# An adaLN transformer block on 8 cores: first stage reordered, loads and sums spread, roundings shared

## The chip, the cores and the metric

The kernel runs on all 8 cores of one Trainium2 chip. Each core computes half of the tokens (1024 of 2048) of one of four batch entries; the cores do not talk to one another. The time is that of the slowest core, in microseconds (us) on the device.

## What is computed

One layer over x of 4 x 2048 x 2048 in fp32, with a vector c per batch entry:

```
mod = silu(c) @ wmod  -> sa, ca, ga, sb, cb, gb     (each 2048 wide; |ga|, |gb| at least 0.25)
h = layernorm(x) * (1 + ca) + sa
x = x + ga * attention(h)          16 heads of 128, rotary embedding on the first 64, then wo
h = layernorm(x) * (1 + cb) + sb
x = x + gb * ffn(h)                ffn: silu(bitlinear(h, w1)) * bitlinear(h, w2), then bitlinear(., w3)
bitlinear(x, w): rmsnorm, then x rounded to 8 bits by its row maximum,
                 w rounded to -1, 0, 1 by the mean of |w| over the whole matrix
```

w1, w2 and w3 are 2048 x 8192 each. Their mean of |w| must be known before the first product with them.

## The kernel before

Five engines run programs of their own, written out by hand and tied by semaphores; each works its list in order. SyncE (SP) issues the plain loads and stores, GpSimd (POOL) those that turn fp32 weights into bf16, and it rotates K and Q. SP's and POOL's loads are two queues on the same 16 DMA engines.

**First stage** (lines 288 to 308, 499 to 600, 907 to 981, 1080 to 1200). TensorE makes the modulation columns `modc` from eight weights `mring` of 2 MB (bf16) each, loaded through a ring of four by POOL (L420). VectorE makes cosine and sine tables in four quarters (L524 to L556) from the positions `rp`, one half of which is loaded at a time into one buffer; SP asks for the second half (L297) after the first four x tiles. Then VectorE normalises x tile by tile, `ln_stats` (L574 to L588): four statistics, their mean, a square root on ScalarE (L927), a reciprocal, and the scaled tile `xh`. TensorE transposes four tiles at a time (`ln_transpose`, L1096), ScalarE and VectorE share the evictions into `h_sb` (L934, L563). For each of the four groups of 512 tokens, TensorE then makes four V tiles (L1112), transposes the next group, and makes K and, in the first two groups, Q of head 0 (L1119). POOL rotates each K and Q in five instructions (`rotate`, L452 to L461).

**Units** (u = 0 to 127: 16 heads of 8 blocks of 128 queries). TensorE makes the scores (L1169), VectorE takes the row maximum (L658), ScalarE the exponential (L991), VectorE normalises (L670); one unit later TensorE transposes the weights (L1179) and VectorE copies them (L648). Beside these each unit has up to two items from a table, `unit_items`, which is the planner of this stage: projections of later heads (16 matmuls of 512 columns), a product with V for two units ("a", L1133), or a modulation row ("m0", "m1"). TensorE's order in a unit is scores, first item, transposes of the unit before, second item. The absolute sums of w1 and w2 (256 tiles of 128 x 1024) go beside this: two per unit, the even ones on ScalarE (L983), the odd ones on VectorE (L653), through a ring of four buffers `absr` that SP fills (L305). POOL loads the next four heads' wv in one DMA (`load_wv`, L437) at u = 0, 32 and 64; two of the four chunks of wo at u = 104 and two after the last projection (`load_wo`, L440). SP reloads the attention output y in one DMA at u = 122 (L336).

**Output projection and second norm** (L689 to L761, L1003 to L1031, L1200 to L1234), then the **feed-forward products** (64 rounds, L785 to L828, L1045 to L1063, L1252): per tile of w1 or w2, ScalarE scales and adds a constant that rounds (`round_w`), VectorE subtracts it and clips to -1, 0, 1 (`make_tern`, two halves and one minimum), TensorE multiplies, and `gate_mult` forms h (`hff`).

**Last stage** (L834 to L888, L1069, L1265 to L1289). The row maxima of |h| are transposed and broadcast to `sbc`. For each of the first 16 tiles of w3, VectorE rounds four blocks of h (`quant3`: a product, L854, and a rounding, L857), then makes the ternary weights of the tile two further on; TensorE's tile j needs the blocks 4j to 4j + 3. 48 more tiles follow without rounding, and `finish` (L883, L888) adds the result to x every 16 tiles. SP loads the gate vector `gbb` (L383) after the last feed-forward product and ahead of the first tile of w3.

Of the kernel before, what the change touches and what calls it, by code (L numbers as in the profile page):

```python
# [8 lines left out]
F32 = mybir.dt.float32  # L9
BF16 = mybir.dt.bfloat16  # L10
AF = mybir.ActivationFunctionType
ALU = mybir.AluOpType
# [24 lines left out]
def unit_items(u):  # L37

    h, i = u // 8, u % 8
    if h < 12:  # L40
# [3 lines left out]
        place = {0: (0, 1), 1: ("a", 2), 2: (3, "m0"), 3: ("a", 4),  # L44
                 4: (5, 6), 5: ("a", 7), 6: (8, "m1"), 7: ("a", 9)}[i]
    elif h < 15:
        p = [("K", h + 1, t) for t in range(4)] + [("Q", h + 1, t) for t in range(2)]
        place = {0: (0, None), 1: ("a", 1), 2: (2, "m0"), 3: ("a", None),
                 4: (3, None), 5: ("a", 4), 6: (5, "m1"), 7: ("a", None)}[i]
    else:  # L50
        p = []
        place = {0: (None, None), 1: ("a", None), 2: ("m0", None), 3: ("a", None),
                 4: (None, None), 5: ("a", None), 6: ("m1", None), 7: ("a", None)}[i]
# [14 lines left out]
for tg in range(4):  # L68
    ITEMS += [("V", 0, 4 * tg + t) for t in range(4)]
    ITEMS.append(("K", 0, tg))  # L70
    if tg < 2:
        ITEMS.append(("Q", 0, tg))
for u in range(NU):
# [30 lines left out]
NABS = 128  # L104


def build(nc):
# [66 lines left out]
    xrg = sb("xrg", [128, 4 * 2048], F32, 149)  # L174
    xh03 = sb("xh03", [128, 4 * 2048], BF16, 97)
# [4 lines left out]
    rp = sb("rp", [64, 1024], F32, 93)  # L180
# [22 lines left out]
    qt3 = sb("qt3", [128, 2 * 1024], F32, 137)  # L203
# [36 lines left out]
    v_bd, v_qt, v_q3, v_acc, v_out = sem("v_bd"), sem("v_qt"), sem("v_q3"), sem("v_acc"), sem("v_out")  # L240
    a_rope, a_silu, a_std, a_ln, a_exp = (
# [45 lines left out]
    def sync_program(e):  # L287
# [3 lines left out]
        e.dma_start(out=rp[:, :],  # L291
                    in_=pos_d[0:1, 0:1024].broadcast_to((64, 1024))).then_inc(ld_small, 16)
        for t in range(4):
            e.dma_start(out=part(xrg, t, 2048),
                        in_=x_d[t * 128:(t + 1) * 128, :]).then_inc(x_ld[t], 16)
        e.wait_ge(v_rope, 12)
        e.dma_start(out=rp[:, :],  # L297
                    in_=pos_d[0:1, 1024:2048].broadcast_to((64, 1024))).then_inc(ld_small, 16)
        for t in range(4, 16):
            e.wait_ge(v_xh, t - 3)  # L300
# [10 lines left out]
        for u in range(NU):  # L311
            for n in (2 * u + 4, 2 * u + 5):
                if n < 256:
                    e.wait_ge((a_abs, v_abs)[n % 2], (n - 4) // 2 + 1)
                    load_abs(n)
# [12 lines left out]
            if u == 122:  # L328
# [3 lines left out]
                            in_=row_d[0:1, :].broadcast_to((128, D))).then_inc(ga_ld, 16)  # L332
                e.wait_ge(pe_g, LAST_PROJ)
                e.wait_ge(y_st[0], 16 * 30)
# [1028 lines left out]
```

## Time and profile before

| | |
|---|---|
| three runs | 2941.4, 3141.0, 3170.9 us; median 3141.0 |
| profiled execution | 2935.9 us; span of its slowest core 2934.4 us |
| busy: TensorE, VectorE, ScalarE, GpSimd | 2451.0, 1963.5, 1348.5, 793.7 us |
| first scores; first maximum of unit 96; of unit 127 | 280; 1050.9; 1333.2 us |
| feed-forward products | 1509 to 2395 us |
| tiles of w3 | 2435 to 2926 us |

In the rows below PE is TensorE's matmuls, PEld its weight loads, DVE VectorE, ACT ScalarE, SPq and POOLq the engines' own queues of instructions, and L12 is line 12 of the kernel. A timeline row gives the start, the duration, the engine, the line and operation, output and input, how many instructions are merged in the row, and in brackets how long the engine stood idle before it and what ended that. The clock is the share of full speed that TensorE was granted, and the DMA share the mean busy share of the 16 DMA engines. A row of a group gives, behind the bar, the busy time, the mean of one instruction, and the idle time before them.

### The profile page before, as it was taken

How to read it: one execution, taken by the hardware profiler on the slowest of the kernel's cores; microseconds unless marked ns; L12 is line 12 of the kernel's file. 1: busy time of each engine (PE TensorE's matmuls, PEld its weight loads, DVE VectorE, ACT ScalarE, POOL GpSimd, SP SyncE). 2: the span in 40 equal slices, each digit the busy share in tenths (PEclk: the TensorE clock that was granted, in tenths of full speed). 3: DMA queues.
4: the chain of work that ended last, by engine and by line, in shares of the span. 5: the costliest groups of instructions: out<-in, count | busy, mean ns of one | idle time of the engine just before them, and what ended most of it. 6: DMA issues, size and time to landing. Idle time of an engine off the chain costs nothing.

```text
span 2934.4 us, 40655 instructions; the slowest of 8 cores (2913.5 to 2934.4 us)
## 1 busy us (share of the span) xinstructions
PE 2451.0 (84%) x13740; PEld 1237.2 (42%) x14000; DVE 1963.5 (67%) x2367; ACT 1348.5 (46%) x1635; POOL 793.7 (27%) x661
## 2 busy tenths in 40 slices
PE   0177889899989985737969999999999967799998
PEld 0143455455545543424434444444444433344443
DVE  2563777677767775756967777777777758954243
ACT  0032445455444543432566666666666642233432
POOL 1013566555556644600002222222222210000000
PEclk9989999999999997978979999999999988999999
DMA  9952777877776778693347667677666653364663
GB/s 180 193 159 56 192 191 183 205 190 200 188 194 185 194 202 197 184 243 129 115 168 234 222 231 233 224 232 226 226 235 227 227 172 115 108 194 136 222 205 111
DMA packets 152461, 552.25 MB, mean 188 GB/s; under 512 B 16944, under 2 KB 24752, under 8 KB 145600
## 3 DMA queue, kind: packets, MB, share of 16 engines
q1 hardware_dynamic: 136128, 465.73, 47.6%
q0 software_dynamic: 16128, 83.89, 17.2%
q8 instruction: 115, 1.88, 0.3%
q14 instruction: 90, 0.74, 0.1%
HBM read 612.71 MB, written 20.74 MB: 216 GB/s over the span
## 4 chain that ended last, share of the span: by engine, by line
PE 53%; DVE 22%; issue 11%; DMA 8%; ACT 2%; another core or an unknown queue 1%; POOL 1%; SPq 1%; DVEq 1%; ACTq 0%; POOLq 0%
PE PA L1252 15%; PE PC L1252 7%; PE PB L1252 7%; PE PC L1119 7%; DVE nm L658 6%; DMA absr<-w 5%; PE PA L1289 4%; PE PC L1112 3%; DVE qt L854 2%; DVE ptr L648 2%; PE PA L1169 2%; PE PC L1289 2%; PE PB L1289 2%; DMA wld<-w 1%
## 5 line engine op out<-in xcount | busy, mean ns | idle before, releaser
L785 DVE TENSOR_SCALAR tern<-wld 128x1024 bf16<-128x1024 f32 x384 | 373.4, 994 | 426.9 <-ACT wld L1045 317.4
L1045 ACT ACTIVATE wld<-wld,cst,rws 128x1024 f32<-128x1024 f32 x384 | 467.8, 1234 | 384.3 <-DMA wld<-w 382.6
L991 ACT ACTIVATE pex<-PA,nm 128x2048 bf16<-128x2048 f32 x128 | 251.8, 1967 | 465.5 <-DVE nm L661 357.1
L1252 PE MATMUL PA<-q,tern 128*128 128x512 bf16 x2007 | 446.9, 380 | 7.4 <-DVE du L760 5.3
L495 POOL TENSOR_TENSOR sqacc<-sqacc,ubuf 128x1024 f32<-128x1024 f32 x64 | 195.8, 3060 | 721.3 <-ACT ubuf L1054 721.3
L1119 PE MATMUL PC<-h_sb,wrg 128*128 128x512 bf16 x1486 | 347.9, 383 | 18.8 <-DMA wrg<-wk 9.6
L658 DVE TENSOR_REDUCE nm<-PA 128x1 f32<-128x2048 f32 x128 | 292.3, 2284 | 85.9 <-PE PA L1169 85.7
L1252 PEld LDWEIGHTS PA<-q,tern 128*128 128x128 bf16 x2048 | 200.6, 98 | 248.6 <-issue 8.2
L1289 PE MATMUL PA<-tern,hff 128*128 128x512 bf16 x1004 | 237.9, 388 | 46.5 <-DVE hff L857 42.1
L452 POOL TENSOR_TENSOR rt<-raw,sinT 32x512 f32<-32x512 f32 x96 | 119.8, 1248 | 443.8 <-ACT raw L948 435.8
L1112 PE MATMUL PC<-wvb,h_sb 128*128 128x512 bf16 x983 | 227.1, 379 | 8.2 <-DVE modacc L618 4.4
L1119 PEld LDWEIGHTS PC<-h_sb,wrg 128*128 128x128 bf16 x1536 | 149.6, 99 | 193.5 <-issue 27.0
L1252 PE MATMUL PC<-q,tern 128*128 128x512 bf16 x1004 | 225.0, 379 | 1.1
L1252 PE MATMUL PB<-q,tern 128*128 128x512 bf16 x1003 | 225.0, 379 | 1.1
L653 DVE TENSOR_REDUCE accw<-absr 128x1 f32<-128x1024 f32 x128 | 155.8, 1218 | 86.8 <-DMA absr<-w 86.1
L1133 PE MATMUL PC<-ptr,vsb 128*128 128x256 bf16 x1024 | 137.0, 292 | 81.3 <-DVE ptr L648 81.3
L1169 PE MATMUL PA<-ksb,qsb 128*128 128x512 bf16 x478 | 127.9, 388 | 58.7 <-ACT pex L991 52.0
L1289 PEld LDWEIGHTS PA<-tern,hff 128*128 128x128 bf16 x1024 | 100.8, 100 | 176.1 <-issue 64.4
L1179 PE MATMUL PB<-idb,pex 128*128 128x128 bf16 x2048 | 142.1, 225 | 37.3 <-DVE ptr L648 37.3
L648 DVE COPY ptr<-PB 128x1024 bf16<-128x1024 bf16 x256 | 163.8, 680 | 8.3 <-PE PB L1179 8.3
L1133 PEld LDWEIGHTS PC<-ptr,vsb 128*128 128x128 bf16 x1024 | 103.9, 104 | 125.0 <-issue 102.7
L1179 PEld LDWEIGHTS PB<-idb,pex 128*128 128x128 bf16 x2048 | 130.7, 101 | 56.3 <-issue 40.2
(190 smaller groups left out, 3213.3 us busy)
## 6 DMA issues: line engine op xcount, KB each, us to landing
wld<-w SPq DMA_DIRECT2D x512, 512.0 KB, 5.7
absr<-w SPq DMA_DIRECT2D x256, 512.0 KB, 6.1
wrg<-wmr POOLq DMA_DIRECT2D x64, 512.0 KB, 9.0
mring<-wmc POOLq DMA_DIRECT2D x8, 2048.0 KB, 50.8
xrg<-x SPq DMA_DIRECT2D x16, 1024.0 KB, 8.3
wvb<-wv POOLq DMA_DIRECT2D x4, 2048.0 KB, 19.5
wrg<-wk POOLq DMA_DIRECT2D x16, 512.0 KB, 7.6
wrg<-wq POOLq DMA_DIRECT2D x16, 512.0 KB, 10.6
```

Of the source, the lines that this page charges most:

```text
L495: e.tensor_tensor(out=sqacc[:, :], in0=sqacc[:, :], in1=ubuf[:, :], op=ALU.add).then_inc(p_sq)
L648: e.tensor_copy(out=ptr4[:, 8 * hf:8 * hf + 8, u % 4 * 128:(u % 4 + 1) * 128], in_=TB[hf].rearrange("p (k s) -> p k s", k=8)).then_inc(v_tc)
L658: e.tensor_reduce(out=nm[:, u % 4:u % 4 + 1], in_=PA[:, :], axis=AX.X, op=ALU.max, negate=True).then_inc(v_max)
L785: e.tensor_scalar(out=part(tn, hf, 1024), in0=part(wld, ring_of(tau, hf) % 4, 1024), scalar1=MAGIC, scalar2=-1.0, op0=ALU.subtract, op1=AL ...
L991: e.activation(out=part(pex, u % 2, 2048), in_=PA[:, :], func=AF.Exp, bias=nm[:, 4 + u % 4:5 + u % 4], scale=SCALE_S, accum_out=lsum[:, u ...
L1045: e.activation(out=part(wld, n % 4, 1024), in_=part(wld, n % 4, 1024), func=AF.Identity, scale=rws[:, col:col + 1], bias=cst[:, 2:3]).then ...
L1112: i = e.matmul(G[n % 2], h_sb[:, kc * T + t * 128:kc * T + (t + 1) * 128], part(wvb, kc, 512), start=(kc == 0), stop=(kc == NKC - 1))
L1119: i = e.matmul(G[n % 2], part(part(wrg, pc % 5, 2048), kc, 128), h_sb[:, kc * T + t * 512:kc * T + (t + 1) * 512], start=(kc == 0), stop=( ...
L1133: i = e.matmul(G[n % 2][:, 0:256], vs[:, kk * 512 + (h % 4) * 128:kk * 512 + (h % 4 + 1) * 128], ptr[:, kk * 512 + (p % 2) * 256:kk * 512 ...
L1179: i = e.matmul(part(TB[hf], j, 128), part(part(pex, u % 2, 2048), 8 * hf + j, 128), idb[:, :], is_transpose=True)
L1252: i = e.matmul(part(us[f % 2], th, 512), part(tn, kc, 128), q12[:, kc * OWN + th * 512:kc * OWN + (th + 1) * 512], start=(kc == 0), stop=( ...
L1289: i = e.matmul(ACC[tt], hff[:, k3 * OWN + tt * 128:k3 * OWN + (tt + 1) * 128], part(tn, k, 512), start=(k3 == 0), stop=(k3 == NFC - 1))
```

## The change

First stage: both halves of the positions are loaded into buffers of their own ahead of the x tiles; K's piece goes between the seventh and the eighth modulation weight, wv is loaded in four quarters; x tiles 6 and later wait for the last modulation weight; the norm works in groups of four tiles with one square root; each group makes K, Q, then V, with the next group's transposes between the V tiles. Units: the product with V is always the second item; sums are read 9 in 4 units (the last in unit 113), three of nine on VectorE and six on ScalarE; wv goes in quarters over four units, the chunks of wo in quarters from unit 98 and from unit 118 on, y in three parts. Last round of the feed-forward and last stage: the first tile of w3 is made after the last scaling of U1 (L828) and the second one behind `dgb` (L846); `gbb` is asked for five tiles later; the odd blocks of h are rounded by ScalarE in two passes.

```diff
-        place = {0: (0, 1), 1: ("a", 2), 2: (3, "m0"), 3: ("a", 4),
-                 4: (5, 6), 5: ("a", 7), 6: (8, "m1"), 7: ("a", 9)}[i]
+        place = {0: (0, 1), 1: (2, "a"), 2: (3, "m0"), 3: (4, "a"),
+                 4: (5, 6), 5: (7, "a"), 6: (8, "m1"), 7: (9, "a")}[i]
...
 for tg in range(4):
-    ITEMS += [("V", 0, 4 * tg + t) for t in range(4)]
     ITEMS.append(("K", 0, tg))
     if tg < 2:
         ITEMS.append(("Q", 0, tg))
+    ITEMS += [("V", 0, 4 * tg + t) for t in range(4)]
 for u in range(NU):
...
-NABS = 128
+ABS_AT = [range(9 * u // 4, min(256, 9 * (u + 1) // 4)) for u in range(NU)]
+ON_DVE = [n % 9 in (1, 4, 7) for n in range(256)]
+ABS_CNT = [sum(1 for m in range(n + 1) if ON_DVE[m] == ON_DVE[n]) for n in range(256)]
+NABS_D = sum(ON_DVE)
+NABS = 256 - NABS_D
...
-        e.dma_start(out=rp[:, :],
-                    in_=pos_d[0:1, 0:1024].broadcast_to((64, 1024))).then_inc(ld_small, 16)
+        for half in range(2):
+            e.dma_start(out=rp[half][:, :], in_=pos_d[0:1, half * 1024:(half + 1) * 1024].broadcast_to(
+                (64, 1024))).then_inc(ld_small, 16)
...
-        e.wait_ge(v_rope, 12)
-        e.dma_start(out=rp[:, :],
-                    in_=pos_d[0:1, 1024:2048].broadcast_to((64, 1024))).then_inc(ld_small, 16)
         for t in range(4, 16):
+            if t == 6:
+                e.wait_ge(mod_ld[3], 32)
             e.wait_ge(v_xh, t - 3)
             e.dma_start(out=part(xrg, t % 4, 2048),
...
-            for n in (2 * u + 4, 2 * u + 5):
-                if n < 256:
-                    e.wait_ge((a_abs, v_abs)[n % 2], (n - 4) // 2 + 1)
-                    load_abs(n)
+            for n in ABS_AT[u]:
+                if n + 4 < 256:
+                    e.wait_ge(v_abs if ON_DVE[n] else a_abs, ABS_CNT[n])
+                    load_abs(n + 4)
...
+            if u in (118, 120, 124):
+                h0, h1 = {118: (0, 7), 120: (7, 14), 124: (14, 15)}[u]
...
-        e.wait_ge(pe_f, 256)
-        e.wait_ge(row_st, 64 * 4)
-        e.dma_start(out=gbb[:, :], in_=row_d[3:4, :].broadcast_to((128, D))).then_inc(gb_ld, 16)
...
             if j == 4:
+                e.wait_ge(pe_f, 256)
+                e.wait_ge(row_st, 64 * 4)
+                e.dma_start(out=gbb[:, :],
+                            in_=row_d[3:4, :].broadcast_to((128, D))).then_inc(gb_ld, 16)
                 e.wait_ge(pe_bd, 3)
...
+        for m in range(7):
+            load_mod(m)
+        load_piece(0)
+        load_mod(7)
+        load_piece(1)
+        for q in range(4):
+            load_wv(0, q)
...
-            if u % 32 == 0 and h < 12:
-                load_wv(h // 4 + 1)
+            if u % 32 < 4 and h < 12:
+                load_wv(h // 4 + 1, u % 32)
             for n in PIECES_AT[u]:
                 load_piece(n)
-            if u == 104:
+            if 98 <= u < 114 and u % 2 == 0:
                 e.wait_ge(pe_g, DONE[("AV", 47, 0)])
-                load_wo(0)
-                load_wo(1)
+                load_wo((u - 98) // 8, (u - 98) // 2 % 4)
+            elif 118 <= u < 126:
+                e.wait_ge(pe_g, LAST_PROJ)
+                load_wo(2 + (u - 118) // 4, (u - 118) % 4)
...
+        def ln_means(tg):
+            if tg:
+                e.wait_ge(v_rs, 2 * tg)
+                e.wait_ge(a_std, tg)
+            e.wait_ge(v_bn, 4 * tg + 4)
+            for q in range(4):
+                e.bn_aggr(out=mv4[:, 2 * q:2 * q + 2], in_=part(st4, q, 24)).then_inc(v_ag)
...
+        def ln_group(tg):
+            for q in range(4):
+                ln_stats(4 * tg + q)
+            ln_means(tg)
+            ln_scales(tg)
+            for q in range(4):
+                ln_apply(4 * tg + q)
...
-            abs_sum(2 * u + 1)
+            for n in ABS_AT[u]:
+                if ON_DVE[n]:
+                    abs_sum(n)
...
-            make_tern(2 * f + 2)
+            if f < NFC - 1:
+                make_tern(2 * f + 2)
...
-            make_tern(2 * f + 3)
+            make_tern(2 * f + 3 if f < NFC - 1 else 128)
...
+        make_tern(129)
...
         def quant3(k3):
-            e.tensor_tensor(out=part(qt3, k3 % 2, 1024), in0=part(hff, k3, OWN), in1=sbc[:, :],
+            if k3 == 3:
+                e.wait_ge(pe_bd, 3)
+            elif k3 % 2 and k3 >= 4:
+                e.wait_ge(a_q3, k3 // 2 - 1)
+            e.tensor_tensor(out=qt3[k3 % 4][:, :], in0=part(hff, k3, OWN), in1=sbc[:, :],
                             op=ALU.mult).then_inc(v_qt)
-            e.wait_ge(v_qt, k3 + 1)
-            e.tensor_scalar(out=part(hff, k3, OWN), in0=part(qt3, k3 % 2, 1024), scalar1=MAGIC,
-                            scalar2=MAGIC, op0=ALU.add, op1=ALU.subtract).then_inc(v_q3)
+            if k3 % 2 == 0:
+                e.wait_ge(v_qt, k3 + 1)
+                e.tensor_scalar(out=part(hff, k3, OWN), in0=qt3[k3 % 4][:, :], scalar1=MAGIC,
+                                scalar2=MAGIC, op0=ALU.add, op1=ALU.subtract).then_inc(v_q3)
...
-            n = 2 * u
-            abs_sum(n, part(absr, n % 4, 1024), abs_ld[n % 4], 16 * (n // 4 + 1))
+            for n in ABS_AT[u]:
+                if not ON_DVE[n]:
+                    abs_sum(n, part(absr, n % 4, 1024), abs_ld[n % 4], 16 * (n // 4 + 1))
...
+        for j in range(62):
+            if j < 16:
+                for k3 in (4 * j + 1, 4 * j + 3):
+                    e.wait_ge(v_qt, k3 + 1)
+                    e.activation(out=qt3[k3 % 4][:, :], in_=qt3[k3 % 4][:, :], func=AF.Identity,
+                                 bias=cst[:, 2:3]).then_inc(a_m3)
+                    e.wait_ge(a_m3, k3 // 2 + 1)
+                    e.activation(out=part(hff, k3, OWN), in_=qt3[k3 % 4][:, :], func=AF.Identity,
+                                 bias=cst[:, 3:4]).then_inc(a_q3)
+            if j == 1:
+                e.wait_ge(v_bd, 9)
+                e.activation(out=ms, in_=ms, func=AF.Sqrt, bias=cst[:, 1:2]).then_inc(a_bd)
+            round_w(130 + j)
...
             e.wait_ge(v_ln, 8 * tg + 8)
-            for t in range(4):
-                project("V", 0, 4 * tg + t)
-            if tg < 3:
-                ln_transpose(tg + 1)
             project("K", 0, tg)
             if tg < 2:
                 project("Q", 0, tg)
+            for t in range(4):
+                project("V", 0, 4 * tg + t)
+                if tg < 3 and t:
+                    ln_transpose(tg + 1, ((0, 1), (2, 3), (4, 5, 6, 7))[t - 1])
...
-                e.wait_ge(v_q3, 4 * g + 4)
+                e.wait_ge(v_q3, 2 * g + 2)
+                e.wait_ge(a_q3, 2 * g + 2)
```

## Rows read from the trace of the kernel before

**Rows 1.** Stretches: length, busy us (count) of PE, PEld, DVE, ACT, POOL, clock, DMA.

```profile
865.00:927.00 62.00, 57.12 (x395) 32.45 (x402) 48.05 (x58) 31.56 (x47) 37.07 (x36) 1.00 0.71 193
280.00:1347.00 1067.00, 870.17 (x5931) 496.98 (x6050) 770.35 (x941) 491.56 (x715) 555.52 (x548) 0.94 0.74 192
```

**Rows 2.** Timeline, start to first scores: start us, us, engine, work, idle before.

```profile
101.10 0.74 DVE L524 TENSOR_SCALAR ra<-rp,tab 64x1024 f32<-64x1024 f32 x1 [44.15 <-DMA rp<-pos]
...
122.31 1.85 PE L1080 MATMUL PC<-hl,mring 128*128 128x2 bf16 x64 [10.48 <-DMA mring<-wmc]
...
146.04 3.57 PE L1096 MATMUL PA<-idb,xh 128*128 128x128 bf16 x32 [21.88 <-DVE modc L597]
...
176.32 1.87 PE L1096 MATMUL PA<-idb,xh 128*128 128x128 bf16 x16 [8.62 <-DVE xh L588]
...
279.99 1.87 PE L1169 MATMUL PA<-ksb,qsb 128*128 128x512 bf16 x4 [6.73 <-POOL ksb L461]
```

**Rows 3.** Timeline of the attention units: maxima, one exponential, one V product.

```profile
281.97 2.29 DVE L658 TENSOR_REDUCE nm<-PA 128x1 f32<-128x2048 f32 x1 [28.30 <-PE PA L1169]
...
640.52 2.29 DVE L658 TENSOR_REDUCE nm<-PA 128x1 f32<-128x2048 f32 x1 [1.11 <-PE PA L1169]
...
649.18 2.29 DVE L658 TENSOR_REDUCE nm<-PA 128x1 f32<-128x2048 f32 x1 [0.76 <-PE PA L1169]
...
651.88 1.97 ACT L991 ACTIVATE pex<-PA,nm 128x2048 bf16<-128x2048 f32 x1 [2.98 <-DVE nm L661]
...
656.18 2.28 DVE L658 TENSOR_REDUCE nm<-PA 128x1 f32<-128x2048 f32 x1
...
663.39 1.91 PE L1133 MATMUL PC<-ptr,vsb 128*128 128x256 bf16 x16 [1.30 <-DVE ptr L648]
...
1050.87 2.29 DVE L658 TENSOR_REDUCE nm<-PA 128x1 f32<-128x2048 f32 x1 [0.91 <-PE PA L1169]
...
1333.19 2.28 DVE L658 TENSOR_REDUCE nm<-PA 128x1 f32<-128x2048 f32 x1
```

**Rows 4.** Waits, 282 to 1343 us: us in total, times, longest.

```profile
DVE accw L653 <- DMA absr<-w: 86.1, 17, 20.7
```

**Rows 5.** DMA queues, whole span: packets, MB, share of 16 engines.

```profile
q1 hardware_dynamic: 136128, 465.73, 47.6%
q0 software_dynamic: 16128, 83.89, 17.2%
```

**Rows 6.** DMA issues, 865:927 and 525:550 us: KB each, median us to landing.

```profile
absr<-w SPq DMA_DIRECT2D x16, 512.0 KB, 6.1
...
absr<-w SPq DMA_DIRECT2D x6, 512.0 KB, 13.5
```

**Rows 7.** Timeline, last products of the feed-forward and tiles of w3.

```profile
2388.08 7.07 PE L1252 MATMUL PC<-q,tern 128*128 128x512 bf16 x32
...
2404.04 0.69 DVE L785 TENSOR_SCALAR tern<-wld 128x1024 bf16<-128x1024 f32 x1 [15.29 <-ACT wld L1045]
...
2412.86 1.22 DVE L794 TENSOR_TENSOR hff<-ubuf,PC 128x1024 bf16<-128x1024 f32 x1
...
2572.82 3.61 PE L1289 MATMUL PA<-tern,hff 128*128 128x512 bf16 x15 [2.67 <-DVE hff L857]
...
2582.56 3.61 PE L1289 MATMUL PA<-tern,hff 128*128 128x512 bf16 x16 [2.67 <-DVE hff L857]
```

**Rows 8.** VectorE's groups, 2426 to 2585 us: count, busy us, mean ns.

```profile
L854 DVE TENSOR_TENSOR qt<-hff,sbc 128x1024 f32<-128x1024 bf16 x64 | 78.0, 1218 | 0.1
L857 DVE TENSOR_SCALAR hff<-qt 128x1024 bf16<-128x1024 f32 x64 | 44.4, 694 | 7.1 <-DVE qt L854 0.5
L785 DVE TENSOR_SCALAR tern<-wld 128x1024 bf16<-128x1024 f32 x32 | 20.6, 687 | 0.3 <-DVE tok L876 0.3
```

**Rows 9.** ScalarE's groups, whole run, shapes apart: count, busy us, mean ns.

```profile
L1045 ACT ACTIVATE wld<-wld,cst,rws 128x1024 f32<-128x1024 f32 x384 | 467.8, 1234 | 384.3 <-DMA wld<-w 382.6
...
L1014 ACT ACTIVATE qta<-h2a,cst 128x2048 bf16<-128x2048 f32 x4 | 8.0, 2002 | 0.4
```

## What the change does to the time: the prediction

> **What bounds the kernel now.** I read the stretches of busy time first, then the timeline around every place where TensorE stands, then the waits and the DMA issues. The 128 attention units take 1067 of the 2934 us, with TensorE busy for 870 of them; in an undisturbed head it is busy for 57.1 of 62 us at full clock [rows 1]. Two things make a unit longer than that. One is the order inside it: a unit with two projections takes 8.66 us (640.52 to 649.18), and the next one 7.00 (649.18 to 656.18), which is VectorE's loop of maximum, wait for the exponential, normalisation and copy; but where the product with V stands first it waits for VectorE's copy, 1.30 us at 663.39 [rows 3]. The other is the DMA: VectorE waited 86.1 us in 17 pieces for tiles of the absolute sums, 20.7 at the longest [rows 4]; such a tile lands 6.1 us after its issue in a quiet head and 13.5 us while a load of wv is under way [rows 6]. In front of the units TensorE stands until 146.04: VectorE waits 44.15 us for the second half of the positions, and all the work behind it comes that much later [rows 2]. Behind the feed-forward products TensorE stands again, because VectorE waits 15.29 us for the first tile of w3, with the last products of h in line behind it; then 16 tiles are bound by VectorE, 9.74 us each [rows 7]. The feed-forward products themselves are TensorE at work without a break, and no edit is there but in the last round.
>
> **The start.** The second half of the positions is now asked for ahead of the x tiles. VectorE was idle from 56.95 to 101.10; without that its four tables and the first four tiles end near 102, or 112 if the second half lands 10 us after the first (an estimate: the two are equal in size and in one queue). The last modulation weight is then the late one. Its product begins at 122.31 [rows 2]. Ahead of it in POOL's queue now stands one K piece: 17.2% of the span, 504.7 us, for 83.89 MB make 6.0 us per MB on POOL's queue, and 1396.8 us for 465.73 MB make 3.0 on SP's [rows 5], so 0.524 MB cost 3.2 us; x tiles 4 and 5 (6.3 us in all) start before it lands and I charge 4. So 129.5, then 1.85 us of product and 0.6 for the vector: transposes at 132.4 instead of 146.04, a gain of 13.6 (20 if nothing delays the weight, 4 if all does). From there to the first scores it took 134 us, with three waits like the 8.62 us at 176.32 and at the end 6.73 us for POOL's rotation of the last K [rows 2]. With K ahead of V that rotation lies under four V products and goes whole. Of the three waits (26 us) I take 4.5: the one square root per four tiles takes a few tenths out of each tile's chain, but VectorE's statistics of a group begin, as before, only after its evictions of the group ahead, and V's first product may now wait for wv, which stands behind seven weights and two pieces. Start: -13.6 - 6.7 - 4.5 = -24.8 us; from -10 to -45.
>
> **Heads 0 to 11.** They take 1050.87 - 281.97 = 768.9 us [rows 3]. With a projection first in each unit the wait at 663.39 goes; what is late next is VectorE's loop. So 24 units of 8.66 and 72 of 7.00: 711.8. To this come:
> - Three loads of wv, each in four quarters over four units. POOL issues the last quarter only after it has rotated the fourth K, some 30 us into the head (four rotations of about 6 us behind the first eviction), and the first V product wants it in the fifth unit, some 34 us into it; 4 us each, 12.
> - The sums: 9 in 4 units instead of 8, six of them on ScalarE. On VectorE a sum lies in the wait for the exponential, so taking sums from it gains nothing; on ScalarE two sums (some 2.5 us) fit between the exponential, which starts 2.7 us into the unit (651.88), and the next one. But the second sum of every nine stands on VectorE, in the unit behind the one with three sums, and takes the slot of a sum that ScalarE does late in that unit: about 4.2 us for a load that lands in 6.1. The unit with two projections, where this falls, has 1.66 us to spare: 0.3 us, 24 times, 7.
> - Normalisations that take twice as long beside POOL's rotations: 5.
>
> Sum 736, a gain of 33; from 5 (the waits remain, only elsewhere) to 45.
>
> **Heads 12 to 15.** From the first maximum to the last, 31 units took 1333.19 - 1050.87 = 282.3 us [rows 3]; the two bursts of wo, two chunks of 4 MB each time, and the load of y fall here. At 7.00 us they would be 217. In units 98 to 113 a unit now asks the DMA for 2.25 sum tiles (1.57 us each), 0.75 pieces and half a quarter of wo (3.16 each): 7.5 us of all engines in a unit of 7.0. At full use that is +0.5, at nine tenths +1.3 a unit; I take 1.0, 16 us, and 4 for the last gate row. 237: a gain of 45; from 20 to 65. After unit 113 no sums are left, so the later wo and y loads have nothing to hold up.
>
> **The last stage.** VectorE no longer meets the first w3 tile ahead of the last products. Its product for the last h starts when TensorE's last one ends (2388.08 + 7.07 = 2395.2) instead of at 2412.86: -17.6 [rows 7]. The two early tiles' weights (2 us of VectorE each) lie under TensorE's last product and under its broadcast; without that cover they would cost 4. The gate vector's load moves behind five tiles, the last of which is asked for when the first round is over; it is wanted after the third, some 25 us later. Then ScalarE takes half of the roundings, and here I expect a loss. VectorE's program for tile j is four products with two roundings, then the ternary weights of tile j+2; ScalarE's is the two odd roundings in two passes each, then the scaling for those same weights. So neither engine can run ahead: VectorE's fourth product releases ScalarE's last rounding, that rounding stands ahead of the scaling, and VectorE stands until the scaling is done. One round: four products at 1.218 and two roundings at 0.694 are 6.3 us [rows 8]; two passes of 1024 columns on ScalarE at about 1.15 (half of 2.00 and the fixed part) 2.3, two scalings of 1.234 2.5 [rows 9]; then VectorE's second half and the minimum, 0.69 each, with gaps of 0.1: 12.6 in all. Rounding wholly on VectorE took 9.74. 15 rounds times 2.8 is +42, and the first tile starts 0.8 later. Were the two engines side by side instead, a round would be 9.74 less two roundings, 8.35: -21. Between these I take the serial one, since both programs are in order. Last stage: +25; from -38 to +35.
>
> **Sum.** -24.8 - 33 - 45 + 25 = -77.8. The profiled execution took 2935.9 us (span 2934.4): 2858. The lowest of the three runs shown, 2941.4, is 0.2% from it; their median, 3141, is 7% above, and the forecast is for executions like the profiled one.
>
> **A rule against it.** When wv is in flight, a sum's tile lands in 13.5 us instead of 6.1 [rows 6]. The Trainium skill (DMA: Bandwidth & Descriptors, Queues, rings and completion order) says that each DMA engine goes round its queues and hands over after a packet; by that rule the sums' queue loses half of each engine for as long as POOL's queue holds anything, and quarters only spread the loss. The trace agrees with it. Its sum is the second rival.
>
> **Rivals.**
> 1. *ScalarE and VectorE overlap in the last stage.* For it: ScalarE is idle for most of that stage. Against it: the order just told. -24.8 - 33 - 45 - 38 = -141: 2795.
> 2. *The loads' contention is only spread.* 20 quarters (12 of wv, 8 of wo) lie in units that also read sums. If a sum's tile is later by half of 13.5 - 6.1 and no slack is left, 20 x 3.7 = 74 us instead of the 28 that I charge: 2904. For it: [rows 6]. Against it: four tiles are asked for ahead, and the old stalls came with one to two whole chunks in one piece.
> 3. *Slower: the tile of one sum in nine is late everywhere.* The place is the unit behind the one with three sums, 28 times. Its price is the landing time less 5.9 us (4.2 + 1.66). At the 9 us of two loads in one another's way, 28 x 3.1 = 87, less the 7 already charged, takes away the gain; at 11.5 it is 157 less 7, and the time 3008. It decides from about 9 us on. For it: quiet heads have the DMA at 0.71 [rows 1], and 2.25 sums in a shorter unit bring that to about 0.8. Against it: that load goes out first of its group.
>
> **Chances.** Forecast 0.62, rival 1 0.15, rival 2 0.15, rival 3 0.08. A measurement of this kernel tells 2% (59 us, so below 2877) from no change. The forecast's own bounds leave about 0.14 of it above that; with rival 1 whole and a little of rival 2, faster is 0.62 x 0.86 + 0.15 + 0.15 x 0.2 = 0.71, slower 0.05 from rival 3, the same 0.24. For 8 in 10: from rival 1 to rival 2, 2795 to 2908. The forecast's own range is 2825 to 2890.
>
> **What would show it.** Right: transposes near 132 and first scores near 255; odd units of 7.0 with V's product second; no wait for a sum's tile above 5 us; a gap of some 22 us before the w3 tiles, and 16 tiles 12 to 13 us apart, with VectorE's idle time released by ScalarE's scaling. Wrong: tiles at 8 to 9 us there (rival 1); waits on the sums' tiles in the units with quarters (rival 2), or in every fourth unit (rival 3); a first stage that still begins near 146.

## The result and the profile after

The changed kernel takes 2922.73 us (median of six runs, 2911.74 to 2927.93); the ratio to the kernel before, measured beside it, is 0.9937 with a 95% interval of 0.991 to 0.9965. It is 0.6% faster, some 18 us, where 2858 us had been forecast; by the bound of 2% it is no change. (In some executions one die of the chip runs at a lower clock and takes longer; all comparisons here leave such executions, or such cores, out.)

The cores differ by up to 21 us inside the attention units, so I cut the run of each core at four instants that its timeline shows (first transposes, first maximum, maximum of the first unit of head 12, last maximum) and take the mean over the eight cores:

| mean over the cores, us | before | after | difference | forecast |
|---|---|---|---|---|
| start to the first transposes | 145.8 | 130.6 | -15.2 | -13.6 |
| from there to the first maximum | 135.9 | 134.0 | -1.9 | -11.2 |
| heads 0 to 11 | 763.2 | 768.4 | +5.2 | -33 |
| heads 12 to 15 (to the last maximum) | 281.0 | 245.6 | -35.4 | -45 |
| last maximum to the end | 1599.4 | 1629.2 | +29.8 | +25 |
| sum | 2925.4 | 2907.9 | -17.5 | -77.8 |

Four of the five stages went the way that was forecast. Heads 0 to 11 did not, and they hold 38 of the 60 us that are missing; the first stage's loop holds 9 and heads 12 to 15 hold 10.

TensorE's timeline of the first stage after the change (start, length, work, idle before), which answers to [rows 2]:

```profile
128.11 3.57 PE L1154 MATMUL PA<-idb,xh 128*128 128x128 bf16 x32 [0.76 <-DVE modc L633]
...
150.61 9.95 PE L1170 MATMUL PC<-wvb,h_sb 128*128 128x512 bf16 x32 [7.75 <-DMA wvb<-wv]
164.09 1.86 PE L1154 MATMUL PA<-idb,xh 128*128 128x128 bf16 x16 [3.52 <-DVE xh L617]
...
184.84 7.07 PE L1170 MATMUL PC<-wvb,h_sb 128*128 128x512 bf16 x32
198.30 1.87 PE L1154 MATMUL PB<-idb,xh 128*128 128x128 bf16 x16 [6.40 <-DVE xh L617]
...
230.81 1.87 PE L1154 MATMUL PA<-idb,xh 128*128 128x128 bf16 x16 [4.81 <-DVE xh L617]
...
248.87 13.98 PE L1170 MATMUL PC<-wvb,h_sb 128*128 128x512 bf16 x64
262.68 1.03 PE L1227 MATMUL PA<-ksb,qsb 128*128 128x512 bf16 x4
```

The transposes start 18 us earlier than in [rows 2], and the scores follow V without the wait of 6.73 us for POOL's rotation. But a wait of 7.75 us for wv is new, the three waits for normalised tokens have only become shorter (14.7 us instead of 26), and after the 7.75 us of idle time TensorE comes back at the lower clock: 32 matmuls take 9.95 us at 150.61, where the granted clock is 0.50 (1.2 GHz) until 154.0, and 7.07 at 184.84, where it is 1.00 (2.4 GHz).

In the heads VectorE now waits longer and oftener for tiles of the sums. Its row among the waits of heads 0 to 11, first before (282 to 1051 us):

```profile
DVE accw L653 <- DMA absr<-w: 31.9, 10, 8.7
```

and after (263 to 1041 us):

```profile
DVE accw L688 <- DMA absr<-w: 93.1, 24, 8.5
```

One of the 24, in head 5, in the timeline of POOL, ScalarE, SyncE's queue and VectorE in turn:

```profile
623.15 0.59 POOL L443 DMA_DIRECT2D wrg<-wmr  x1
623.73 0.54 POOL L443 DMA_DIRECT2D wrg<-wq  x1
624.25 0.66 POOL L443 DMA_DIRECT2D wrg<-wmr  x1
...
623.93 1.05 ACT L1030 ACTIVATE absr<-absr 128x1024 f32<-128x1024 f32 x1
...
625.14 13.34 SPq L313 DMA_DIRECT2D absr<-w  x5
...
636.86 1.22 DVE L688 TENSOR_REDUCE accw<-absr 128x1 f32<-128x1024 f32 x1 [8.42 <-DMA absr<-w]
```

This is the second sum of a group of nine (number 100). Its tile goes into the slot of sum 96, which ScalarE ends at 625.1; the load goes out at 625.14, just behind three pieces on POOL's queue; VectorE is ready for it at 628.4 and has it at 636.86, 11.7 us after the issue where a quiet head had 6.1 [rows 6]. The unit takes 14.2 us instead of 8.66. It is the third rival's place, and its arithmetic: 11.7 less 5.9 is 5.8, and the unit is 5.5 longer. The place is typical: of the 93.1 us, 85.2 in 22 waits are for the second sum of a group. The landing is not: over the eight cores, these loads (184 in heads 0 to 11, without the first group) take 3.4 to 12.3 us, 6.9 in the mean, and head 5's is among the longest. It goes with the number of POOL's loads that are under way when the tile's load goes out:

| POOL's loads under way | sum tiles | mean us to landing |
|---|---|---|
| none | 31 | 4.7 |
| one or two | 120 | 6.6 |
| three or more | 33 | 9.9 |

VectorE is ready for the tile 3.6 us after the issue in the mean, where the forecast had 4.2.

Last stage after the change: TensorE, then VectorE, then ScalarE:

```profile
2430.12 5.11 PE L1348 MATMUL PA<-tern,hff 128*128 128x512 bf16 x16 [2.82 <-ACT hff L1124]
...
2442.61 5.30 PE L1348 MATMUL PA<-tern,hff 128*128 128x512 bf16 x16 [3.93 <-ACT hff L1124]
...
2443.71 0.69 DVE L822 TENSOR_SCALAR tern<-wld 128x1024 bf16<-128x1024 f32 x1 [3.73 <-ACT wld L1094]
...
2441.32 1.15 ACT L1124 ACTIVATE hff<-qt,cst 128x1024 bf16<-128x1024 f32 x1
2442.37 2.36 ACT L1094 ACTIVATE wld<-wld,cst,rws 128x1024 f32<-128x1024 f32 x2
```

Two tiles lie 12.49 us apart (9.74 before [rows 7]). ScalarE ends its last rounding, then scales; VectorE stands for 3.73 us and goes on when the first scaling ends. This taking of turns by two in-order engines, called the ping-pong below, is that of the forecast, which had 12.6 us a round.

### The profile page after: what moved, and what is told of

Read it like the earlier page. It is cut to its first block, busy times and chain, and to the rows that moved or that the text cites. A ratio compares the mean times of both kernels' runs of the same rounds, so it can differ in the third digit from the quotient of the medians.

```text
span 2920.9 us, 41019 instructions; the slowest of 8 cores (2894.6 to 2920.9 us)
## 1 busy us (share of the span) xinstructions
PE 2502.3 (86%) x14000; PEld 1239.4 (42%) x14000; DVE 1889.1 (65%) x2268; ACT 1448.4 (50%) x1773; POOL 808.7 (28%) x685
## 3 DMA queue, kind: packets, MB, share of 16 engines
q0 software_dynamic: 19584, 83.89, 17.5%
## 4 chain that ended last, share of the span: by engine, by line
DVE 27%; issue 20%; PE 19%; DMA 18%; ACT 11%; POOL 1%; another core or an unknown queue 1%; SPq 1%; DVEq 1%; ACTq 0%; POOLq 0%
DMA absr<-w 8%; ACT wld L1094 7%; DVE tern L822 6%; DMA wld<-w 6%; DVE nm L693 6%; PE PA L1348 5%; PE PC L1170 3%; DVE ptr L683 3%; PE PC L1177 3%; PE PC L1348 2%; PE PB L1348 2%; DVE qt L897 2%; DVE ubuf L866 2%; DVE hff L831 2%; DMA mring<-wmc 2%
## 5 line engine op out<-in xcount | busy, mean ns | idle before, releaser
L1177 PE MATMUL PC<-h_sb,wrg 128*128 128x512 bf16 x1536 | 354.4, 385 | 17.3 <-DMA wrg<-wk 9.6
L1348 PE MATMUL PA<-tern,hff 128*128 128x512 bf16 x1024 | 265.6, 419 | 62.2 <-ACT hff L1124 60.2
L1170 PE MATMUL PC<-wvb,h_sb 128*128 128x512 bf16 x1024 | 243.0, 394 | 18.0 <-DMA wvb<-wv 18.0
L1227 PE MATMUL PA<-ksb,qsb 128*128 128x512 bf16 x512 | 138.8, 395 | 92.0 <-ACT pex L1038 92.0
L1348 PEld LDWEIGHTS PA<-tern,hff 128*128 128x128 bf16 x1024 | 107.2, 106 | 212.8 <-issue 116.1
L1030 ACT ACTIVATE absr<-absr 128x1024 f32<-128x1024 f32 x171 | 179.7, 1056 | 14.5 <-DMA absr<-w 14.4
L688 DVE TENSOR_REDUCE accw<-absr 128x1 f32<-128x1024 f32 x85 | 103.4, 1217 | 125.1 <-DMA absr<-w 125.1
L1170 PEld LDWEIGHTS PC<-wvb,h_sb 128*128 128x128 bf16 x1024 | 102.7, 101 | 145.3 <-issue 36.5
## 6 DMA issues: line engine op xcount, KB each, us to landing
wrg<-wk POOLq DMA_DIRECT2D x16, 512.0 KB, 10.3
```

The lines of the kernel that those rows point to most:

```text
L1030: e.activation(out=buf, in_=buf, func=AF.Abs, accum_out=accw[:, n:n + 1]).then_inc(a_abs)
L1170: i = e.matmul(G[n % 2], h_sb[:, kc * T + t * 128:kc * T + (t + 1) * 128], part(wvb, kc, 512), start=(kc == 0), stop=(kc == NKC - 1))
L1177: i = e.matmul(G[n % 2], part(part(wrg, pc % 5, 2048), kc, 128), h_sb[:, kc * T + t * 512:kc * T + (t + 1) * 512], start=(kc == 0), stop=( ...
L1348: i = e.matmul(ACC[tt], hff[:, k3 * OWN + tt * 128:k3 * OWN + (tt + 1) * 128], part(tn, k, 512), start=(k3 == 0), stop=(k3 == NFC - 1))
```

## The experiments

Theories for heads 0 to 11: *late slot* (the tile of sum 1 of every nine goes into a slot that ScalarE frees too late) and *contention* (2.25 tiles a unit and the quarters fill the DMA, whoever reads). For the last stage: the ping-pong, against loads or TensorE's clock. Stage times below are means over the eight cores, as in the table; heads 0 to 11 with one and the same code took 766.5 to 773.6 in five runs, and with another 749.4 and 757.1 in two and 762.0 on four cores of a third, so differences of some 10 us there prove nothing. An experiment starts from the kernel after the change where nothing else is said.

**The slot.**

```
-ON_DVE = [n % 9 in (1, 4, 7) for n in range(256)]
+ON_DVE = [n % 9 in (0, 4, 7) for n in range(256)]
```

> VectorE takes the sums 0, 4 and 7 of every nine instead of 1, 4 and 7; nothing else. Late slot (the tile of sum 1 goes into a slot that ScalarE frees late in the unit ahead): VectorE's wait for sum tiles in the units falls from 125 us to below 40, heads 0 to 11 from 777 to 735-745, the median from 2923 to about 2885. Contention (2.25 tiles a unit and the quarters of wv and wo fill the DMA, whoever reads): the wait only moves, heads 0 to 11 stay within 5 us of 777.

Median 2897.82 us, ratio to before 0.9791 (0.9747 to 0.9835). Heads 0 to 11 take 749.4 instead of 768.4, heads 12 to 15 232.1 instead of 245.6. VectorE's row among the waits of all heads (125.1 us in 29 without this edit):

```profile
DVE accw L688 <- DMA absr<-w: 40.4, 17, 9.7
```

85 us of VectorE's waiting go and 33 us of time: the late slot is real, but it is not all; 735 to 745 had been expected. In part the waiting only moves. In heads 0 to 11 (means over the cores) VectorE's waits for tiles fall from 83.9 to 19.1 us, but ScalarE's rise from 9.8 to 30.3 and TensorE's for wv from 10.3 to 19.2. What is left comes in bursts. DMA of this run in one such stretch, 372 to 406 us (queue's packets, MB and share; then KB and median us to landing):

```profile
q0 software_dynamic: 864, 3.15, 59.2%
q1 hardware_dynamic: 1532, 4.71, 43.1%
...
absr<-w SPq DMA_DIRECT2D x8, 512.0 KB, 14.3
```

The two queues together fill the engines, and a tile lands in 14.3 us with no slot late; one unit there takes 14.4 us. The Trainium skill (DMA: Bandwidth & Descriptors, Queues, rings and completion order) has each engine go round its queues; the trace agrees as far as POOL's pieces hold up SyncE's tiles, but no run here tells that from a limit of the memory.

**Two sums a unit again.**

```
-ABS_AT = [range(9 * u // 4, min(256, 9 * (u + 1) // 4)) for u in range(NU)]
-ON_DVE = [n % 9 in (1, 4, 7) for n in range(256)]
+ABS_AT = [range(2 * u, 2 * u + 2) for u in range(NU)]
+ON_DVE = [n % 2 == 1 for n in range(256)]
```

> Sums back to two in each unit, the even ones on ScalarE and the odd ones on VectorE; nothing else. Late slot: VectorE's wait for sum tiles falls below 40 us and heads 0 to 11 take 740-750; heads 12 to 15, which now hold sums up to the last unit beside all loads of wo, take 255-270 instead of 249. Contention: heads 0 to 11 the same gain here, as less is read in each unit. The two differ by the run with sums 0, 4, 7: if both runs gain alike it was the slot, if this one alone does it was the rate.

Heads 0 to 11 take 750.9, heads 12 to 15 261.1; ratio 0.9899 (0.986 to 0.9938). The gain in heads 0 to 11 is that of the run with the slot mended, so no cost of the rate of nine sums in four units is seen there, and with the right slot they save 29 us in heads 12 to 15. (The first stage, whose code is the same, was 6 us longer in this run.)

**Loads whole again.** wv in one go at the head of every fourth head, wo in two bursts:

```
-            if u % 32 < 4 and h < 12:
-                load_wv(h // 4 + 1, u % 32)
+            if u % 32 == 0 and h < 12:
+                for q in range(4):
+                    load_wv(h // 4 + 1, q)
...
-            if 98 <= u < 114 and u % 2 == 0:
...
+            if u == 104:
...
```

> The loads of wv and wo issued whole again at the places of the kernel before (four quarters in one go); y stays split, sums stay 9 in 4 units. Spreading helps: VectorE's wait for sum tiles in heads 0 to 11 rises from about 100 to 130 us or more and TensorE's 10 us wait for wv goes; heads 0 to 11 take 785-800, heads 12 to 15 go from 249 to 265-280. Contention only spread: both stretches stay within 6 us of 777 and 249.

Ratio 0.9912 (0.9869 to 0.9955). Heads 0 to 11 take 757.8, 10.6 less than with quarters; heads 12 to 15 take 254.6, 9 more. So spreading wo helps as meant (heads 12 to 15 took 242.7 to 245.6 in five runs with quarters), and spreading wv seems not to: TensorE's wait of 10 us for wv is gone, and VectorE's for tiles, 101.1 us in 26 on the slowest core, is hardly longer than 93.1. Neither theory had that sign for wv. By itself the 10.6 us is hardly more than the spread between runs; the last pair of runs below decides it.

**Scaling ahead of the roundings.**

```
             if j < 16:
+                round_w(130 + j)
                 for k3 in (4 * j + 1, 4 * j + 3):
...
-            round_w(130 + j)
+            if j >= 16:
+                round_w(130 + j)
```

> In the first 16 rounds of the last stage ScalarE scales the weights of tile j+2 ahead of its two roundings of h instead of behind them; nothing else. Ping-pong of two in-order engines: a round falls from 12.49 us to 8.4-9.0 (VectorE: four products of 1.22, two roundings of 0.69, three passes of 0.69 for the weights), the stage by 50-60 us, the median to about 2866. If the rounds are held by the weights' loads or by TensorE at the granted clock of 0.77 instead, they stay above 11.5.

Median 2884.4, ratio 0.9744 (0.97 to 0.9788); the last stage 1587.8 instead of 1629.2. Neither expectation: two tiles take 20.6 us together, 10.3 each. TensorE's tiles:

```profile
2459.45 6.06 PE L1350 MATMUL PA<-tern,hff 128*128 128x512 bf16 x16 [4.13 <-ACT hff L1125]
...
2468.80 3.62 PE L1350 MATMUL PA<-tern,hff 128*128 128x512 bf16 x16
...
2480.01 6.02 PE L1350 MATMUL PA<-tern,hff 128*128 128x512 bf16 x16 [4.14 <-ACT hff L1125]
```

VectorE's waits from 2380 to 2560 us (after the change: 60.3 us in 28 for ScalarE's scaling):

```profile
DVE tern L822 <- PE PC L1350: 29.4, 8, 4.3
DVE tern L822 <- ACT wld L1094: 4.5, 2, 3.9
```

The ping-pong is gone and a new wait has come: there are three buffers of ternary weights, and the one for tile j+2 is free only when TensorE has done tile j-1, whose first matmuls are slow behind an idle stretch (6.06 us for 16 instead of 3.62).

**Rounding on VectorE again.** quant3 rounds all four, ScalarE none:

```
-            if k3 % 2 == 0:
-                e.wait_ge(v_qt, k3 + 1)
...
+            e.wait_ge(v_qt, k3 + 1)
...
```

> All four roundings of h in a round back on VectorE, as in the kernel before; ScalarE only scales weights; all else as after the change. If ScalarE's place in the round is the loss: a round goes from 12.49 to 9.7-9.8 us, the last stage by 35-45 us, the median to about 2882. If the w3 loads, now asked for ahead of the gate vector, hold it: above 11.5.

Ratio 0.9743 (0.9718 to 0.9768), median 2877.44, last stage 1582.3.

```profile
2432.85 3.61 PE L1334 MATMUL PA<-tern,hff 128*128 128x512 bf16 x15 [2.67 <-DVE hff L898]
...
2442.59 3.61 PE L1334 MATMUL PA<-tern,hff 128*128 128x512 bf16 x16 [2.67 <-DVE hff L898]
2452.33 5.10 PE L1334 MATMUL PA<-tern,hff 128*128 128x512 bf16 x16 [2.67 <-DVE hff L898]
```

9.74 us a tile, as before the change. ScalarE's share of the rounding costs 47 us. Against the kernel before, the stage is 17.1 us shorter, which is the step of 17.6 us for the w3 tile that no longer stands ahead of the last h: between the last feed-forward product and the first tile of w3 TensorE's timeline has 22.6 us here and 40.0 before.

**First stage: V first again.** POOL also sends wv and the pieces behind the eight modulation weights again:

```
 for tg in range(4):
+    ITEMS += [("V", 0, 4 * tg + t) for t in range(4)]
     ITEMS.append(("K", 0, tg))
...
-                if tg < 3 and t:
-                    ln_transpose(tg + 1, ((0, 1), (2, 3), (4, 5, 6, 7))[t - 1])
+            if tg < 3:
+                ln_transpose(tg + 1, range(8))
...
```

> The order of the first stage undone (V before K and Q, the transposes of the next group behind all four V products, wv and the pieces issued behind the eight modulation weights); positions, square roots in fours and all later parts as after the change. By the prediction's steps the reorder is worth 11 us between the first transpose and the first maximum: 135.7 becomes 143-150. If instead the wait for wv and the idle stretches that it makes eat what the reorder gives: 132-139, no change.

Median 2912.5, ratio 0.985 (0.9816 to 0.9884). From the first transposes to the first maximum 117.6 us instead of 134.0: the reorder costs 16 us there (one and the same first stage took 133.4 to 140.1 in eight runs), and both expectations were wrong. The first transposes come at 126.7 instead of 130.6, so the K piece ahead of the last weight costs the 4 us that the forecast charged.

```profile
146.80 16.51 PE L1168 MATMUL PC<-wvb,h_sb 128*128 128x512 bf16 x62 [13.72 <-DMA wvb<-wv]
...
187.44 1.06 PE L1152 MATMUL PB<-idb,xh 128*128 128x128 bf16 x16
...
242.91 1.86 PE L1225 MATMUL PA<-ksb,qsb 128*128 128x512 bf16 x4 [6.73 <-POOL ksb L475]
```

wv (13.72) and the rotation (6.73) are waited for, but not one of the three waits for normalised tokens is left. VectorE's waits for the square roots, in the kernel before (146 to 282 us) and here (127 to 244), show what the groups of four change: ScalarE takes each root behind its evictions, and now there is one root instead of four.

```profile
DVE mv L581 <- ACT mv L927: 22.4, 12, 7.6
DVE ln L604 <- ACT ln L973: 7.5, 3, 6.3
```

**K first, transposes in one block.** Only the second half of that edit (with ScalarE's evictions to match):

```
                 project("V", 0, 4 * tg + t)
-                if tg < 3 and t:
-                    ln_transpose(tg + 1, ((0, 1), (2, 3), (4, 5, 6, 7))[t - 1])
+            if tg < 3:
+                ln_transpose(tg + 1, range(8))
```

> As after the change, with K and Q still first, but the transposes of the next 512 tokens in one block behind the four V products instead of between them. If the interleaved transposes keep VectorE's evictions and with them its next group late: TensorE's waits for normalised tokens (14.7 us in three) vanish, first transpose to first maximum 134 becomes 112-120 (mean over the cores). If K in front is what costs: 130 or more.

116.4 us, and no wait for normalised tokens. So it is the interleaving, not K in front. VectorE's timeline of the kernel after the change, without this edit, shows how:

```profile
170.86 0.99 DVE L579 TENSOR_SCALAR h_sb<-PB,modc 128x512 bf16<-128x512 bf16 x2 [3.80 <-PE PB L1154]
175.20 1.90 DVE L579 TENSOR_SCALAR h_sb<-PA,modc 128x512 bf16<-128x512 bf16 x4 [3.35 <-PE PA L1154]
177.02 9.58 DVE L590 BATCH_NORM_STATS2 st<-xrg 128x6 f32<-128x512 f32 x16
```

VectorE evicts transposes that TensorE deals out between V products, waits for each, and only then begins the statistics of the next group, at 177.02; TensorE wants that group at 191.9 and gets it at 198.30.

**The kernel before with V second, nothing else.**

```
-        place = {0: (0, 1), 1: ("a", 2), 2: (3, "m0"), 3: ("a", 4),
-                 4: (5, 6), 5: ("a", 7), 6: (8, "m1"), 7: ("a", 9)}[i]
+        place = {0: (0, 1), 1: (2, "a"), 2: (3, "m0"), 3: (4, "a"),
+                 4: (5, 6), 5: (7, "a"), 6: (8, "m1"), 7: (9, "a")}[i]
...
+        evict(unit_items(NU - 1)[1])
```

> The kernel before with one edit: the product with V second in its unit (in all heads). By the prediction's step the wait of 1.3 us for VectorE's copy goes: heads 0 to 11 go from 769 to 735-750, the whole by 25-35 us. If the tiles' loads set the pace of the heads anyway: 760-772, and the whole within 10 us of the kernel before.

Ratio to before 0.9914 (0.9884 to 0.9945); heads 0 to 11 748.6 instead of 763.2, heads 12 to 15 276.4 instead of 281.0. The stage is in the range that the step expected. On the slowest core heads 9 and 11 take 59.7 and 59.2 us (61.8 before), but head 1 takes 68.7 (62.2 before). Waits of its heads 0 to 11 (31.9 us in 10 in the kernel before):

```profile
DVE accw L653 <- DMA absr<-w: 56.5, 20, 14.8
```

Shorter units ask for tiles faster: a quiet head gives 2.1 to 2.6 us, the heads with waits give less or lose.

**No loads of tiles in the heads.** Only the first four tiles are loaded, and all 256 sums are taken of them: this leaves out 252 loads of 512 KB.

```
                 if n + 4 < 256:
-                    e.wait_ge(v_abs if ON_DVE[n] else a_abs, ABS_CNT[n])
-                    load_abs(n + 4)
...
-                    abs_sum(n, part(absr, n % 4, 1024), abs_ld[n % 4], 16 * (n // 4 + 1))
+                    abs_sum(n, part(absr, 1 + k % 3, 1024), abs_ld[1 + k % 3], 16)
```

> As after the change, but the tiles of the absolute sums are loaded only once: the 256 sums of the attention units are taken of the first four tiles (VectorE always of the first, ScalarE of the other three), so 126 MB less are read. What the units take without any wait for tiles, and with the DMA relieved: the prediction's 711.8 for heads 0 to 11 plus 5 for normalisations, so 715-725 instead of 768 (mean over the cores), if tiles alone hold the heads. If 745 or more remain, something besides the tiles holds them (wv, the pieces, the order of the unit).

Heads 0 to 11 take 725.1, heads 12 to 15 228.4 (one execution). The one wait for a load that is left in heads 0 to 11 (slowest core, 730.6 there) is that for wv:

```profile
PE PC L1171 <- DMA wvb<-wv: 11.7, 3, 4.5
```

**Mended versions.** The slot, the scaling first, and the weights of tile j+2 made in the middle of round j+1:

```
                 for k3 in range(4 * j, 4 * j + 4):
                     quant3(k3)
...
+                    if k3 % 4 == 1 and j:
+                        make_tern(128 + j + 1)
-            if j + 2 < 64:
+            if 15 <= j < 62:
                 make_tern(128 + j + 2)
```

> Three edits together: VectorE takes sums 0, 4, 7 of nine; ScalarE scales ahead of its roundings; and VectorE makes the weights of tile j+2 between the second and third product of round j+1, so that it doesn't wait for TensorE's tile j-1 (that wait, 25.3 us, held the rounds of the kernel with scaling first at 10.25 us). VectorE's own work then sets the round: four products, two roundings, three passes, 8.4-8.7 us; last stage 55-62 us shorter than after the change, heads 20-30 us, the median 2835-2850. If TensorE's restarts at the lower clock hold the rounds, they stay at 10 or more and the median near 2862.

Median 2829.68, ratio to before 0.9585 (0.956 to 0.9609), last stage 1560.3. The last stage is 69 us shorter, more than the 55 to 62 expected, and heads 0 to 11, at 757.1, only 11, less than the 20 to 30.

```profile
2430.69 3.61 PE L1352 MATMUL PA<-tern,hff 128*128 128x512 bf16 x16 [1.08 <-ACT hff L1127]
...
2438.83 3.61 PE L1352 MATMUL PA<-tern,hff 128*128 128x512 bf16 x16 [1.07 <-ACT hff L1127]
```

The tiles come 8.14 us apart, and the first matmuls of each are at full clock: 16 in 3.61 us, against 5.30 after the change. Busy time in a like stretch of this kernel (length, PE, PEld, DVE, ACT, POOL, clock, DMA, GB/s):

```profile
2360.00:2470.00 110.00, 94.30 (x416) 40.65 (x416) 104.52 (x123) 90.69 (x82) 0.00 (x0) 0.96 0.46 153
```

VectorE is busy for 95% of it: now it is the first rival's case, with all three engines side by side.

On top of that, another order of the first stage (K and Q of the first 512 tokens, then V, transposes as a block, then K and Q; K before V at the end; both pieces behind the eighth weight), and then also wv whole:

```
+START = ("K0", "V0", "T1", "V1", "T2", "K1", "V2", "T3", "K2", "K3", "V3")
```

> The three mended edits of the run before, and another order in the first stage: K and Q of the first 512 tokens first, then V, and from there V, the next transposes as one block, K and Q; in the last 512 tokens K before V; the K and Q pieces behind the eighth modulation weight. The wait for wv partly covered (7 us), no wait for VectorE's group, the last rotation under V: first transpose to first maximum 105-113 instead of 134 (mean over the cores), first transpose at 127; the rest as in the run before; median 2800-2812. If the first stage is held by the loads of wv whatever stands ahead of it: 117 or more, median 2813-2820.

> As the run with the new order of the first stage, and wv issued in one go at the head of every fourth head instead of a quarter a unit. Loads whole took 10.6 us less in heads 0 to 11 where VectorE's ninth sum was late; if that holds with the slot mended, heads 0 to 11 fall by 8-12 us (mean over the cores) against the run with quarters, median 2790-2802; if quarters cost only together with the late slot, within 4 us.

The first has a ratio to before of 0.9523 (0.9494 to 0.9552) and takes 2806.6 and 2817.0 us; on cores 0 to 3 of its profile the stages are 126.4, 114.1, 762.0, 232.2 and 1561.1. The second takes 2786.4 and 2796.2 us, where the kernel before took 2946.7 to 2957.0 beside it: about 5.5% less, the fastest version here (no interval was given for it). Its stages are 126.7, 113.8, 737.4, 231.9 and 1560.7. So the first stage came out just above what was expected, since TensorE still waits 10.8 us for wv. On cores 0 to 3 heads 0 to 11 take 736.4 with wv whole against 762.0 with quarters, more than the 8 to 12 us expected: quarters cost there, and TensorE's wait for wv, 19.9 us in the heads with quarters, is gone.

## Why the prediction was wrong

- **Start, -13.6.** Right, -15.2. The positions came early, the last weight became the late one, and the piece ahead of it cost 4.
- **First stage's loop, -6.7 - 4.5.** Wrong: -1.9. The rotation went as told. The step "I take 4.5" hid two large numbers of opposite sign. With V first and transposes in a block, the other edits there are worth 18.3 us (135.9 to 117.6). Normalising in groups of four, which was charged "a few tenths out of each tile's chain", is the likely cause, since the waits for the square roots fall from 22.4 to 7.5 us; no run has it alone. Dealing the transposes out between V products takes back 17.6 (134.0 to 116.4). The forecast named both halves, the statistics that wait for the evictions and the late wv, but priced neither.
- **Heads 0 to 11, -33.** This is the step that failed: the price of the tiles, "0.3 us, 24 times, 7". The rest of the sum came out: without any loads of tiles the stage takes 725.1, of which 8.7 are waits for wv (mean over the cores), so 716.4 for the 711.8 + 5 of the forecast. That it fits so closely is in part luck: units with two projections took 8.1 there (without the waits for wv), not 8.66, and the others 7.24, not 7.00. (The normalisations said to take twice as long beside POOL's rotations took 1.06 us instead of 0.77 in the kernel before, in the mean.) The tiles cost 43 us (768.4 less 725.1), not 7, and 41 of the 43 lie in the first and fifth units of the heads, where the second sum of nine stands: the third rival's place and mechanism, which had a chance of 0.08. Two terms were mis-sized. VectorE has 3.6 us from the issue to its turn, not 4.2, and the tile lands after 6.9, not after the 6.1 of a quiet head; both are means, and the landing runs from 3.4 to 12.3, the longer the more of POOL's loads are under way. The forecast's own formula with these, 24 x (6.9 - 3.6 - 1.66), gives 39 of the 41: the 0.3 was a small difference of three larger times, and took over the errors of all of them. Moving the sum to another slot gave back 19 us, and 11 and 6 in later runs; what remains with it comes as longer waits of ScalarE and for wv. V second alone made 14.6 of the 46 us that 711.8 + 5 supposes, since waits for tiles rose from 31.9 to 56.5 us with it (slowest cores).
- **wv in quarters.** The 12 us were right as a wait (10.3 after the change), but nothing came back for them: whole loads are 10.6 us better, and 25.6 with the slot mended. Against rival 2 (contention only spread), quarters of wv do worse than that, and for wo it fails, since spreading gains 9.
- **Heads 12 to 15, -45.** -35.4. Here too the late sum is the difference (31.9 us of waiting in 5 places, 0.8 with the slot mended): with that edit 232.1, below the forecast of 237.
- **Last stage, +25.** +29.8. The -17.6 was -17.1 (rounding on VectorE against the kernel before). The serial round was 12.49 for 12.6, and ScalarE's roundings cost 47 for 42.8: two of the first rounds are longer than the steady ones (14.1 and 13.8 us). Rival 1 was wrong for this code, but the stage could have been had its way: with two lines of each engine's program moved, a round takes 8.14 and the stage is 39 us shorter than before, for its 38.

Left open: by what means POOL's loads hold up the tiles (the engines that both queues share, or the memory), and why heads 1 to 5 suffer more of it than heads 9 to 11.

## What to carry to other kernels

A landing time belongs to the place where the load goes out, not to the kernel: read it in the very unit in which the slot comes free, with its spread, and look at what the other queue sends just ahead (4.7 us with nothing there, 9.9 with three loads or more). A price that is a small difference of larger times carries all their errors, once for each time it is paid (here 24). When work is shared between two in-order engines, write down both programs of one round side by side; who stands ahead of whom decides more than how the work is divided (12.49, 10.3 and 8.14 us for the same instructions). And a faster loop asks for its data faster, so a stall removed inside it is worth only what the loads leave.

## What was not expected of the hardware

With the same code the heads took 749.4 and 757.1 us in two runs (means over the cores), and 735.7 to 764.7 on the cores of one of them, while the last stage agreed within 5 us on all cores: here the stage that lives on loads varies by some per cent, the one bound by engines hardly at all. After the change every round of the last stage left TensorE idle for 2.7 to 4.2 us (7.4 ahead of the first), and the next 16 matmuls took 5.1 to 6.5 us instead of 3.61; from 2430.1 to 2433.0 us, for one, the granted clock was 0.50. Behind 1.07 us of idle time, in the first mended version, they ran at 1.00. The length of the idle time alone does not tell: with the rounding on VectorE, 2.67 us of it is followed by 3.61 us at 2442.59 (clock 1.00) and by 5.10 at 2452.33 (0.70). The slow matmuls lengthen a round only where another engine waits for them, as VectorE does in the run with the scaling first; after the change it waits for ScalarE alone. In stretches of 110 us of that stage the granted clock was 0.83 after the change and 0.96 in the first mended version.
